# Inverse square root of a layer norm: a two-step polynomial against a shift seed and three Newton steps

### Which function is being tuned?

```python
def _layernorm(x, axis=-1, eps=1e-05):
    m = jnp.mean(x, axis=axis, keepdims=True)
    v = jnp.var(x, axis=axis, keepdims=True)
    return (x - m) / jnp.sqrt(v + eps)
...
x = _layernorm(x + _L0_attn_ref(x, ...))             # causal linear attention, 16 heads of 64, 128 features
x = _layernorm(x + _L0_xattn_ref(ctx_1024, x, ...))  # differential cross attention to 77 tokens
x = _layernorm(x + _L0_ffn_ref(x, ...))              # shared expert and 4 of 16 experts per token
```

### What was edited?

`inverse_root` computes the same function in other steps. Before, the seed is one instruction (the bits times -0.5 plus a constant), followed by one Newton-like step of three instructions and one cubic step of four: 9 instructions with the one that adds eps. After, the seed is two instructions (an integer shift right by one, then the constant minus that), followed by three Newton steps of three instructions each: 12 with the eps. All are on 128x4 and all are linked as before. Nothing else differs.

```diff
             def inverse_root():
                 v, a, r = root_v[:, :, 0], root_a[:, :, 0], rstd[:, :, 0]
                 link(dve.tensor_scalar(v, mv[:, :, 1], LN_EPS, None, ALU.add))
-
-                link(dve.tensor_scalar(r.bitcast(I32), v.bitcast(I32), -0.5, float(0x5F3759DF), ALU.mult, ALU.add))
-
-                link(dve.tensor_tensor(a, r, r, ALU.mult))
-                link(dve.scalar_tensor_tensor(a, a, -0.5 * 0.375, v, ALU.mult, ALU.mult))
-                link(dve.scalar_tensor_tensor(r, a, 1.5 * 0.375, r, ALU.add, ALU.mult))
-                link(dve.tensor_tensor(a, r, r, ALU.mult))
-                link(dve.scalar_tensor_tensor(a, a, 64 / 9, v, ALU.mult, ALU.mult))
-                link(dve.scalar_tensor_tensor(a, a, -10 / 3, a, ALU.add, ALU.mult))
-                link(dve.scalar_tensor_tensor(r, a, 5.0, r, ALU.add, ALU.mult))
+                link(dve.tensor_scalar(a.bitcast(I32), v.bitcast(I32), 1, None, ALU.logical_shift_right))
+                link(dve.tensor_scalar(r.bitcast(I32), a.bitcast(I32), -1.0, float(0x5F3759DF), ALU.mult, ALU.add))
+                for _ in range(3):
+                    link(dve.tensor_tensor(a, r, r, ALU.mult))
+                    link(dve.scalar_tensor_tensor(a, a, -0.5, v, ALU.mult, ALU.mult))
+                    link(dve.scalar_tensor_tensor(r, a, 1.5, r, ALU.add, ALU.mult))
```

### Where does the old version spend its time?

The page is one execution under the profiler, slowest core; times in us unless marked ns, Lnnn a source line. Parts: engine busy times, 40 slices in busy tenths (PEclk is TensorE's granted clock), DMA queues, the critical chain, the costliest instruction groups (busy, mean ns, idle before and its releaser), DMA issues.

```text
span 772.8 us, 24252 instructions
## 1 busy us (share of the span) xinstructions
PE 730.7 (95%) x9544; PEld 508.4 (66%) x9544; DVE 535.8 (69%) x1513; ACT 433.3 (56%) x880; POOL 272.0 (35%) x320
## 2 busy tenths in 40 slices
PE   5979999999999999999999999999879999999994
PEld 2547666766676676667666765677667787776553
DVE  7478655468646687875658688448989657963787
ACT  4867776355665644457566253763126766665342
POOL 6222111101133110535312045231075357556873
PEclk9999999999999999999999999999999999999998
DMA  8335677414000000411300042043396325422652
GB/s 279 149 89 155 195 147 173 128 35 147 3 3 2 2 2 2 130 49 45 97 3 2 1 128 78 18 164 140 118 323 185 105 72 177 147 100 74 229 184 101
DMA packets 55182, 80.79 MB, mean 105 GB/s; under 512 B 12576, under 2 KB 43424, under 8 KB 54560
## 3 DMA queue, kind: packets, MB, share of 16 engines
q1 hardware_dynamic: 48416, 62.71, 26.8%
q0 software_dynamic: 5376, 15.47, 5.1%
q10 hardware_dynamic: 1280, 1.05, 0.5%
HBM read 42.65 MB, written 33.41 MB: 98 GB/s over the span
## 4 chain that ended last, share of the span: by engine, by line
PE 71%; DVE 21%; ACT 2%; issue 2%; DMA 2%; SPq 1%; ACTq 0%; DVEq 0%
PE ps L1661 32%; PE ps L1667 15%; PE ps L1759 8%; PE ps L1740 3%; PE ps L1884 3%; PE ps L1775 3%; DVE xmax L1523 3%; PE ps L1803 2%; DVE st L1328 1%; PE ps L1776 1%; PE ps L1948 1%; DVE rows L1349 1%; SPq L766 1%; DVE attn_mem L1489 1%; PE ps L1869 1%
## 5 line engine op out<-in xcount | busy, mean ns | idle before, releaser
L968 POOL TENSOR_TENSOR qk<-square,qk 128x512 f16<-128x512 f32 x64 | 75.9, 1188 | 261.0 <-ACT qk L1060 260.8
L1661 PE MATMUL ps<-x_split,w_qkv 128*128 128x512 f16 x384 | 95.5, 387 | 2.7 <-DVE qk L1485 1.9
L1667 PEld LDWEIGHTS ps<-attn_mem 128*64 128x64 f32 x1920 | 78.3, 138 | 24.1 <-issue 21.9
L1667 PE MATMUL ps<-attn_mem 128*64 128x65 f32 x1920 | 92.9, 226 | 0.4 <-issue 0.4
L990 POOL DMA_INDIRECT rows_out<-attn_mem,dest x64 | 62.8, 981 | 39.6 <-ACT attn_mem L1161 25.2
L1485 DVE SCALAR_TENSOR_TENSOR qk<-ps,qk 128x512 f16<-128x512 f32 x64 | 43.8, 684 | 42.9 <-ACT square L1057 42.8
L983 POOL DMA_INDIRECT rows_in<-rows,slot_i x48 | 47.5, 989 | 72.0 <-DVE slot_i L1422 59.9
L1063 ACT ACTIVATE attn_mem<-ps 128x512 f32<-128x512 f32 x64 | 37.7, 594 | 61.9 <-PE ps L1740 61.9
L1101 ACT ACTIVATE prob<-ps 128x512 f32<-128x512 f32 x96 | 52.9, 603 | 21.6 <-PE ps L1667 12.2
L1661 PEld LDWEIGHTS ps<-x_split,w_qkv 128*128 128x128 f16 x384 | 37.6, 99 | 38.2 <-issue 5.9
L1661 PE MATMUL ps<-attn_mem,w_qkv 128*128 128x128 f16 x512 | 55.1, 219 | 3.6 <-issue 2.7
(11 more groups left out here) (310 smaller groups left out, 1858.7 us busy)
## 6 DMA issues: line engine op xcount, KB each, us to landing
attn_mem<-rows_in SPq DMA_DIRECT2D x64, 144.0 KB, 2.9
late_mem<-ffn_w SPq DMA_DIRECT2D x17, 384.0 KB, 4.4
rows_in<-zero_row SPq DMA_DIRECT2D x32, 144.0 KB, 4.8
up_split<-late_mem SPq DMA_DIRECT2D x16, 256.0 KB, 2.7
x_stage<-xT SPq DMA_DIRECT2D x4, 512.0 KB, 5.6
down_split<-late_mem SPq DMA_DIRECT2D x16, 128.0 KB, 3.7
rows<-x SPq DMA_DIRECT2D x4, 512.0 KB, 6.9
xq<-late_mem SPq DMA_DIRECT2D x32, 64.0 KB
```

Of the source, the lines that this page charges most:

```text
L968: pool.tensor_tensor(parts[:, 3, :], square[:, n % 2, :], parts[:, 2, :], ALU.subtract).then_inc(p_sql.sem, 1)
L1661: ins = pe.matmul(dst, lhs(i), rhs(j), start=first and n == 0, stop=last and n == 2)
L1667: ins = pe.matmul(dst[at:at + COLS, :], lhs[:, at:at + COLS], rhs, start=start, stop=stop)
```

### How long did it take before?

| | before |
|---|---|
| median of three runs | 776.34 us |
| the profiled execution's own time | 774.56 us |
| span in its trace | 772.8 us |
| TensorE busy | 730.7 us, 95% |
| VectorE busy | 535.8 us, 69%, 1513 instructions |
| ScalarE busy | 433.3 us, 56% |
| GpSimd busy | 272.0 us, 35% |
| chain that ended last | TensorE 71%, VectorE 21%, ScalarE 2%, issue 2%, DMA 2% |
| mean granted TensorE clock | 0.989 |

### Faster or slower?

New time over old: 1.011, so slower.

The kernel takes 788.25 us after the change (median of four executions, 783.31 to 789.67) against 776.98 us for the kernel before beside it (774.56 to 778.22), 11.3 us more by these medians. These four lie high: seven more executions of the same kernel took 781.27 to 785.96 us, and the median of all eleven is 784.6 us. The ratio over all eleven is 1.011, with a 95% interval of 1.0068 to 1.0152: slower by about 8.5 us, 5.3 to 11.8. Run again later, beside 24 executions of the kernel before, it took 784.36 us against 776.64 us, ratio 1.0097 (1.0065 to 1.0128), about 7.5 us.

What follows compares the result with a forecast made beforehand. TensorE was taken as the fullest engine (95%), with VectorE 21% of the path to the end. Seven calls at 0.6 us gave 776.34 + 4.2 = 780.5 us; predicted 780.4 us, range 777.0 to 784.0 us.

Steps and rivals of the forecast that it cites:

- upper bound: Whole kernel: all twelve inverse-root calls on the path, 7.3 us added, giving 783.6 us.
- The price of one instruction: In each inverse-root call on VectorE: 0.20 us per linked instruction, waits included; three more cost 0.6 us a call.
- seven of twelve calls: Calls at about 748, 760, 766 us near the end and 158, 298, 527, 650 us: on the chain, 4.2 us.
- counted ones: The seven calls priced as on the chain, 0.6 us each; some of the four earlier ones might be partly hidden.
- VectorE is idle for 31% of the span: Ground for expecting VectorE to take the five calls not on the chain in slack; one or two might come on.

### Why was the prediction wrong?

The forecast was 780.4 us, slower by 4 us (its own sum gave 780.5 us), with an upper bound of 783.6 us. The kernel took 788.25 us against 776.98 us. Part of that is luck of the draw: over eleven executions it lost 8.5 us (ratio 1.011, 1.0068 to 1.0152), and 7.5 us when it was run again. Even the smallest of these losses is nearly twice the forecast 4 us.

- **The price of one instruction was right.** Each added instruction costs 0.20 us with its wait for the one before. Three more made an undisturbed call 2.4 us long instead of 1.8 us.
- **The count of the calls on the path was too low, and this is the main cause.** The prediction took seven of twelve calls, 4.2 us, and left five to VectorE's idle time. One of the five, at 568 us, was on the chain of before already and was overlooked, because the chain had been read in chosen stretches and not along its whole length. Three more (at 238, 379 and 733 us) had almost no slack and came onto the chain: at 243.6 us TensorE had run with no gap, and after the change it waited for VectorE and started 0.57 us later. The prediction had let calls that come onto the path cancel against counted ones that stay hidden; three came on, and all seven counted ones were still on it. Eleven calls at 0.6 us are 6.6 us. The main cause is the three short dependent instructions added to each of these eleven calls, 33 of the 36, in an engine's fixed order and on a path with almost no slack. Three useless linked reciprocals a call, on top of the old form, gave 6.1 us of loss (ratio 1.0078, 1.0049 to 1.0108). With GpSimd's additions cut to four columns in both forms, so that the calls differed by the count alone (7.3 us over all twelve, 5.4 us over the nine on the chain), the new form was 7.1 us slower by the medians. With the new form in the eight first and second norms alone, the loss was 3.3 us by the ratio (1.0043, 1.0015 to 1.0071), and it was 2.9 us (1.0037, 1.0014 to 1.0061) with the four third norms alone.
- **"VectorE is idle for 31% of the span" said nothing of the slack.** The idle time of an average does not sit behind a given call. Behind the calls at 238 and 379 us VectorE goes through a queue of work, one item of which frees a buffer that TensorE waits for.
- **The upper bound was no bound.** The prediction set it at all twelve calls times 0.6 us, 783.6 us. It left out that one of these instructions can last longer than 0.16 us. In the traces, a VectorE instruction of the calls with two inputs, or a `tensor_scalar` of one, that starts while GpSimd runs an addition or a subtraction lasts until that one ends. One such hold stood inside a call that the prediction had priced (block 1's third norm, at 748 us), where a 128x4 instruction took 1.14 us. After the change four holds of 0.58 to 1.19 us fell into the same call, and it took 5.7 us instead of 2.7 us. The prediction did not take up that the chain of before passes ScalarE and TensorE between this call and the next (751.3 to 755.6 us), by which a late norm reaches TensorE. After the change TensorE stood idle there for 3.65 us, and its granted clock was 0.57 from 760 to 764 us, as it ran again.
- **How much of the time the holds make is not settled.** In the traces they are 2.7 us of the 9.9 us by which the calls grew, and between the starts of the third norms of blocks 1 and 2 the changed kernel fell back by 4.2 us, of which the count is 0.6 us. In the times, what is left of 7.5 to 8.5 us beside the 6.6 us of the count is 1 to 2 us and lies within the intervals. The new form in the third norms alone, with the holds in its trace, lost only 2.9 us. The executions of the new form spread over 6 us or more, from 781.1 to 787.7 us when it was run again, and the slowest shows the lowest mean granted clock and the fastest the highest: 0.984 at 787.73 us and 0.990 at 781.09 us. The two that were profiled have three and five stretches at half clock before TensorE's work ends; what sets their number was not found.

### What carries over to other kernels?

A chain of tiny dependent instructions costs its number, here 0.20 us each, whatever it computes; count them over every call before looking at how good each step is. When a change adds a small delay in many places, follow the chain along its whole length, and ask of each call off it how much it is off by: in this kernel, whose fullest engine is busy 95% of the time, eleven of twelve calls were on the chain in the end. And look at what GpSimd does around the chain: the 0.20 us no longer held for most instructions that began while it ran an addition or a subtraction.

### What did the runs show of the hardware that was not expected?

- A 128x4 instruction of VectorE, 0.16 us by itself, took up to 1.25 us beside GpSimd's 128x512 additions and up to 1.08 us beside its 128x512 subtractions. Held were `tensor_tensor` and `scalar_tensor_tensor` with two inputs, and `tensor_scalar` with one, in float32 and int32 (1.02 and 1.20 us at the start of block 0's third norm). A reciprocal with one input was not held (three in 0.60 us, during one GpSimd addition of 1.26 us).
- GpSimd's indirect DMA instructions (0.96 us each) held none of them: beside those, at 568 to 570 us of the kernel before and at 653 to 655 us of the changed one, the calls' instructions with two inputs took 0.16 to 0.18 us. No such hold fell on the first two norms but one of 0.30 us, at 442 us, beside a subtraction.
- The order of the starts decides. VectorE's instruction at 753.86 us began 0.02 us before GpSimd's and took 0.16 us; the one at 755.78 us began 0.10 us after GpSimd's and took 1.19 us.
- After a stretch of 5 us in which TensorE was busy for 1.77 us, ending in a wait of 3.65 us, its mean granted clock over the next 4 us was 0.57, most of them at 1.2 GHz, and a matmul of 128x512 took 0.63 us instead of 0.38 us. Over the whole span the mean granted clock was 0.986 and 0.984 in the two profiled executions of the new form, and 0.990 in that of the new form with GpSimd's additions cut.
